# Self and cross attention: turning the probabilities on VectorE in 32x32 squares instead of on TensorE

## The chip, the cores and the metric

The kernel runs on one core of a Trainium2 chip. Its engines are TensorE (PE in the profile; PEld is its weight load), VectorE (DVE), ScalarE (ACT), GpSimd (POOL) and SyncE (SP). They run beside each other and wait for one another by semaphores. The metric is the device time of one launch in microseconds; less is better.

## The reference, cut to what matters

128 sequences of 64 tokens with 160 channels go through three parts: a small cross attention with 20 heads of 8 channels ("ip" in the profile), a transformer block whose self and cross attention have 20 heads of 64 channels (the two stages "att"), and a gated feed-forward ("ff"). The change touches the two stages of the second part:

```python
def _attention(x, ctx, wq, wk, wv, wo, bo):
    q = (x @ wq).reshape(B, N, HEADS, DHEAD).transpose(0, 2, 1, 3)
    k = (ctx @ wk).reshape(B, M, HEADS, DHEAD).transpose(0, 2, 1, 3)
    v = (ctx @ wv).reshape(B, M, HEADS, DHEAD).transpose(0, 2, 1, 3)
    sim = jnp.einsum('bhid,bhjd->bhij', q, k) * SCALE
    attn = jax.nn.softmax(sim, axis=-1)
    out = jnp.einsum('bhij,bhjd->bhid', attn, v)
    return out.transpose(0, 2, 1, 3).reshape(B, N, INNER) @ wo + bo

n = _layer_norm(x, ln1_g, ln1_b)
x = x + _attention(n, n, ...)          # self: keys and values from n
n = _layer_norm(x, ln2_g, ln2_b)
x = x + _attention(n, context, ...)    # cross: keys and values from the context
```

Here N = M = 64, 20 heads of 64 channels, all in float32.

## The kernel before, in words

The 8192 tokens are 16 groups of 512 (8 sequences). A stage runs its 16 groups one after the other, and the second stage follows the first in the same loop. A group is ten units (loop variable s, 0 to 9). A unit is 128 columns of the projections, which is two heads: queries (project_queries), keys (project_keys) and a part of the values (project_values), each four matmuls of 512 columns (six for keys and values in cross attention) into one PSUM bank, from which ScalarE copies it to SBUF. Two units make a quad (w, 0 to 4): four heads by eight sequences, 32 score matrices of 64x64, which lie in one tile of 128 rows x 1024.

A quad's chain: score (L754 on, 32 small matmuls, two records each in the trace); on VectorE the maximum (L234) and the shift (L241); on ScalarE the exponential (L262); on VectorE the sum (L251) and the inverse (L258); on GpSimd the multiplication by it (L275). The probabilities then have queries on rows, but the product with the values needs keys on rows: TensorE turns them with eight 128x128 transposes (L286), four to a unit, into the bank `turned`, and ScalarE copies each half to `probT` (L269). Then times_values (the value products, L783) and two copies of its result to SBUF (output, L631). Three tiles `e` rotate between the shift and the transposes.

All engines work in order, and the order is written out by hand, unit by unit, in one `body` (or loop) per engine. In an even unit 2x, TensorE runs the scores of quad x-1 and the value products of quad x-3; indices below zero mean quads of the group before. TensorE's order in a unit is: queries, [an output projection in units 5, 6, 7], scores, value products, keys, four transposes, [another output projection in unit 5], values. Unit 0 begins with the transposes of the normalised input (turn), has its queries after the scores and its value products after the queries.

The output projection (project_out, L795) of the group before works through four tiles of 128 tokens in units 5 (two of them), 6 and 7. It has a single bank, so each waits for VectorE's add (L466) of the one before. VectorE's order is: in even units maximum and shift of one quad, in odd units sum and inverse of the same quad; besides these, the split of the normalised input (rest_lo, L447 and L450) in unit 0, which project_queries waits for, statistics of the next group in units 2 and 3, its normalisation (L409) in units 5 and 6, and the adds in units 5, 6 and 7, where the first add comes after the sum and the inverse of unit 5. In cross attention VectorE also splits the context in unit 0 (L681).

Two PSUM banks take the three projections in turn, so the keys of a unit wait until the values of the unit before are copied, and the values until the queries of the same unit are.

Of the kernel before, what the change touches and what calls it, by code (L numbers as in the profile page):

```python
# [33 lines left out]

# [7 lines left out]
ACT = mybir.ActivationFunctionType  # L42
# [148 lines left out]
class QuadSoftmax:  # L191
# [4 lines left out]

    def __init__(self, nc, ctx, tag):
# [11 lines left out]
        self.turned = pb("turned")  # L209
        self.y = pb("y")  # L210
        self.proj = [pb(f"proj{i}") for i in range(2)]
# [4 lines left out]
        self.probT = sb("probT", [P, 2, 4, 2, 64])  # L216
# [7 lines left out]
        self.transposed = sem("transposed")  # L224
        self.copied = sem("copied")
# [38 lines left out]
    def copy(self, act, g, w, z):  # L264
        g1, w1 = before(g, w, 1)
        act.wait_ge(self.transposed, 2 * (g * QUADS + w) + z + 1)
        if real(g1):
            act.wait_ge(self.valued, g1 * QUADS + w1 + 1)
        act.activation(self.probT[:, z, :, :, :].rearrange("p k c i -> p (k c i)"), self.turned[:], ACT.Copy)\  # L269
           .then_inc(self.copied, 1)  # L270

# [6 lines left out]
    def transpose(self, pe, identity, g, w, z):  # L278
        n = 2 * (g * QUADS + w) + z
        pe.wait_ge(self.normed, g * QUADS + w + 1)  # L280
        if n > 0:
            pe.wait_ge(self.copied, n)
        for k in range(4):
            r, t = divmod(k, 2)
            first = 4 * z + 2 * t
            last = pe.transpose(self.turned[:, k * P:(k + 1) * P],  # L286
                                self.e[w % 3][:, r, first:first + 2, :].rearrange("p q j -> p (q j)"), identity[:])
        last.then_inc(self.transposed, 1)
# [180 lines left out]
def attention(nc, loads, ln, self_ctx, ff_ctx, self_w, cross_w, ff_matrices, x1, x2, x3, ctx_dram, identity, wos, bos, early,  # L469
# [9 lines left out]
    with ExitStack() as ctx:  # L479
# [45 lines left out]
        c_bank = [sm.y[:], sm.proj[1][:]]  # L525
        x_bank = [sm.proj[0], sm.turned]
# [70 lines left out]
        def _(act):  # L597
            def queries_in(g, s):
                g0, n = last_scored(g, s)
                act.wait_ge(q_out, g * UNITS + s + 1)  # L600
                if real(g0):
                    act.wait_ge(sm.scored, n)
                act.activation(queries[s % RING][:], sm.proj[s % 2][:], ACT.Copy).then_inc(q_in, 1)  # L603

            def keys_in(g, s):
# [4 lines left out]
                act.activation(keys[s % RING][:], sm.proj[(s + 1) % 2][:], ACT.Copy).then_inc(k_in, 1)  # L610

            def values_in(g, s):
                act.wait_ge(v_out, g * UNITS + s + 1)
                if real(g - 1):
# [4 lines left out]
                               sm.proj[s % 2][:].rearrange("p (t c) -> p t c", c=n), ACT.Copy).then_inc(v_in, 1)  # L619
# [15 lines left out]
            def body(g, stage, m, front, tail):  # L635
                for s in range(UNITS):
                    x, late = divmod(s, 2)
                    one, two, three = (front if x >= n else tail for n in (1, 2, 3))
# [6 lines left out]
                    if front:  # L645
                        queries_in(g, s)
                    if not late and three:
# [3 lines left out]
                    if s == 7 and front:  # L651
                        output(g, 0, 1)
                    if front:
                        keys_in(g, s)
                    if two:
                        sm.copy(act, *before(g, x, 2), late)
# [9 lines left out]
        def _(dve):  # L666
            def body(g, stage, m, front, tail):
                for s in range(UNITS):
                    x, late = divmod(s, 2)
                    one = front if x >= 1 else tail  # L670
# [30 lines left out]
        def _(pe):  # L701
            def project_queries(g, u):
                cols, bank = slice(u * P, (u + 1) * P), sm.proj[u % 2]
# [3 lines left out]
                else:  # L707
                    pe.wait_ge(k_in, g * UNITS + u)
# [9 lines left out]
            def project_keys(g, u):  # L718
                cols, bank = slice(u * P, (u + 1) * P), sm.proj[(u + 1) % 2]
# [947 lines left out]
```

## Time and profile before

| | |
|---|---|
| median of 3 runs (lowest to highest) | 2759.62 us (2755.65 to 2760.92) |
| the profiled execution: time, and span from its first to its last instruction | 2757.03 us, 2755.2 us |
| busy, share of the span: TensorE / VectorE / ScalarE / GpSimd | 97% / 51% / 54% / 30% |
| turning on TensorE: 1280 transposes, mean 273 ns, overlapping | 192.7 us busy |
| ScalarE's copies of the turned probabilities: 320 of 596 ns | 190.6 us busy |
| score matmuls, first and last start | 513.1 us, 2453.7 us |

The scores run from 513 to 2454 us, so self and cross attention take some 1940 us of the span; the rest is the ip part before and the feed-forward behind. In the page of the profile the busy time of an engine is added up over its instructions; TensorE's matmuls overlap each other, so 97% doesn't mean that it works at its peak. In a timeline a row begins with the start in us and the duration in us; the brackets at the end hold the idle time of the engine before it and what ended it.

### The profile page before, as it was taken

The numbers are of one execution on the slowest core, as the hardware profiler recorded it, in microseconds if no ns is written. First come the engines' busy times: TensorE is split into PE (matmuls) and PEld (weight loads), VectorE is DVE, ScalarE is ACT, GpSimd is POOL, SyncE is SP. The second block draws the span as 40 slices with busy tenths as digits, with TensorE's granted clock in tenths as the row PEclk, the third lists the DMA queues.
The fourth block names the chain that finished last, engine by engine and source line by source line (L and its number), as shares of the span: only waits on it lengthen the run. The fifth ranks groups of instructions, "written<-read, shape, count | busy, mean of one in ns | idle before, by whom it ended". The sixth has DMA issues, their size and how long they took to land. (4 is left out here: it accounts for less than half of the span.)

```text
span 2755.2 us, 91619 instructions
## 1 busy us (share of the span) xinstructions
PE 2670.6 (97%) x39168; PEld 2248.2 (82%) x39168; DVE 1415.6 (51%) x2289; ACT 1479.5 (54%) x2638; POOL 824.2 (30%) x584
## 2 busy tenths in 40 slices
PE   7989999899999999999999999999999999989999
PEld 5767777678888888888888888888888888877887
DVE  6997877554444444444545434444444344425554
ACT  6666666556556655666555555555555555532222
POOL 3434434323223232322222222222222222223343
PEclk9999999999999999999999999999999999999999
DMA  2222121210000000100111010000100000002211
GB/s 72 70 68 68 46 68 39 70 40 17 16 19 28 16 16 16 30 16 16 30 42 49 24 33 24 28 24 24 31 24 24 24 24 24 16 12 62 59 58 53
DMA packets 132911, 97.97 MB, mean 36 GB/s; under 512 B 5088, under 2 KB 132576, under 8 KB 132576
## 3 DMA queue, kind: packets, MB, share of 16 engines
q1 hardware_dynamic: 123936, 82.97, 10.3%
q10 hardware_dynamic: 8640, 9.70, 1.2%
q8 instruction: 311, 5.10, 0.7%
q14 instruction: 24, 0.20, 0.0%
HBM read 71.69 MB, written 20.97 MB: 34 GB/s over the span
## 5 line engine op out<-in xcount | busy, mean ns | idle before, releaser
L275 POOL TENSOR_TENSOR att_sm_e<-att_sm_e,att_sm_inverse 128x1024 f32<-128x1024 f32 x160 | 304.8, 1905 | 1437.8 <-DVE att_sm_inverse L258 1437.8
L251 DVE TENSOR_REDUCE att_sm_total<-att_sm_e 128x16 f32<-128x1024 f32 x160 | 195.0, 1219 | 391.1 <-ACT att_sm_e L262 391.0
L795 PE MATMUL att_sm_y<-att_wo,att_outs 128*128 128x160 f32 x2560 | 370.7, 300 | 5.2 <-DVE ln_xo L466 4.4
L795 PEld LDWEIGHTS att_sm_y<-att_wo,att_outs 128*128 128x128 f32 x2560 | 359.8, 191 | 15.0 <-issue 6.3
L631 ACT ACTIVATE att_outs<-att_sm_out 128x512 f32<-128x512 f32 x320 | 177.4, 596 | 340.2 <-PE att_sm_out L783 291.1
L234 DVE TENSOR_REDUCE att_sm_top<-att_sm_scores 128x16 f32<-128x1024 f32 x160 | 195.6, 1223 | 294.8 <-PE att_sm_scores L764 294.2
L618 ACT ACTIVATE att_values<-att_sm_proj 128x512 f32<-128x512 f32 x320 | 191.6, 599 | 253.9 <-PE att_sm_proj L749 253.9
L610 ACT ACTIVATE att_keys<-att_sm_proj 128x512 f32<-128x512 f32 x320 | 191.3, 598 | 176.0 <-PE att_sm_proj L733 175.3
L603 ACT ACTIVATE att_queries<-att_sm_proj 128x512 f32<-128x512 f32 x320 | 189.7, 593 | 93.2 <-PE att_sm_proj L715 93.2
L241 DVE TENSOR_TENSOR att_sm_e<-att_sm_scores,att_sm_top 128x1024 f32<-128x1024 f32 x160 | 195.9, 1224 | 19.4
L764 PEld LDWEIGHTS att_sm_scores<-att_keys,att_queries 64*64 64x64 f32 x10240 | 163.9, 135 | 45.7 <-issue 45.5
L286 PEld LDWEIGHTS att_sm_turned<-identity_sb,att_sm_e 128*128 128x128 f32 x1280 | 159.5, 140 | 48.6 <-issue 2.6
L286 PE MATMUL att_sm_turned<-identity_sb,att_sm_e 128*128 128x128 f32 x1280 | 192.7, 273 | 3.9 <-ACT att_sm_probT L269 2.0
L269 ACT ACTIVATE att_sm_probT<-att_sm_turned 128x512 f32<-128x512 f32 x320 | 190.6, 596 | 3.1 <-PE att_sm_turned L286 3.1
L764 PE MATMUL att_sm_scores<-att_keys,att_queries 64*64 64x64 f32 x10240 | 185.8, 221 | 0.0
L783 PE MATMUL att_sm_out<-att_sm_probT,att_values 64*64 64x64 f32 x10240 | 183.3, 220 | 2.0 <-ACT att_sm_probT L269 1.5
L783 PEld LDWEIGHTS att_sm_out<-att_sm_probT,att_values 64*64 64x64 f32 x10240 | 167.5, 136 | 12.8 <-issue 10.3
L466 DVE TENSOR_TENSOR ln_xo<-att_sm_y,ln_xr 128x160 f32<-128x160 f32 x128 | 41.1, 321 | 264.9 <-PE att_sm_y L795 264.9
L262 ACT ACTIVATE att_sm_e<-att_sm_e 128x1024 f32<-128x1024 f32 x160 | 168.0, 1050 | 1.4 <-DVE att_sm_e L241 1.4
L934 ACT ACTIVATE ff_gate<-ff_gate_p,ff_b_sb 128x512 f32<-128x512 f32 x80 | 55.0, 688 | 176.9 <-PE ff_gate_p L994 176.9
L1233 ACT ACTIVATE ip_probT<-ip_turned 128x512 f32<-128x512 f32 x160 | 96.0, 600 | 64.3 <-PE ip_turned L1474 64.2
L1309 DVE TENSOR_REDUCE ip_top<-ip_scores 128x16 f32<-128x1024 f32 x80 | 97.7, 1221 | 50.0 <-PE ip_scores L1462 49.4
(180 smaller groups left out, 5772.9 us busy)
## 6 DMA issues: line engine op xcount, KB each, us to landing
x<-ln_xo SPq DMA_DIRECT2D x48, 320.0 KB, 2.4
ln_x<-x SPq DMA_DIRECT2D x48, 320.0 KB, 2.9
ln_xr<-x SPq DMA_DIRECT2D x48, 320.0 KB, 3.1
ip_c_x<-in_ctx SPq DMA_DIRECT2D x16, 512.0 KB, 4.8
att_c_x<-in_ctx SPq DMA_DIRECT2D x16, 512.0 KB, 4.0
ip_x<-in_x SPq DMA_DIRECT2D x16, 320.0 KB, 5.6
ln_xr<-in_x SPq DMA_DIRECT2D x16, 320.0 KB, 3.5
out<-ln_xo SPq DMA_DIRECT2D x16, 320.0 KB, 2.4
```

What stands on the lines that cost most here:

```text
L234: dve.tensor_reduce(self.top[:], self.scored_keys(), axis=AX.X, op=ALU.max).then_inc(self.topped, 1)
L241: dve.tensor_tensor(self.e[w % 3][:].rearrange("p r q j -> p (r q) j"), self.scores[:].rearrange("p r (q j) -> p (r q) j", j=64), self.top ...
L251: dve.tensor_reduce(self.total[:], self.e[w % 3][:], axis=AX.X, op=ALU.add).then_inc(self.summed, 1)
L269: act.activation(self.probT[:, z, :, :, :].rearrange("p k c i -> p (k c i)"), self.turned[:], ACT.Copy)\
L275: pool.tensor_tensor(e, e, self.inverse[:].rearrange("p r q -> p (r q)").unsqueeze(2).broadcast_to([P, 16, 64]), ALU.mult).then_inc(self.n ...
L286: last = pe.transpose(self.turned[:, k * P:(k + 1) * P], self.e[w % 3][:, r, first:first + 2, :].rearrange("p q j -> p (q j)"), identity[:])
L603: act.activation(queries[s % RING][:], sm.proj[s % 2][:], ACT.Copy).then_inc(q_in, 1)
L610: act.activation(keys[s % RING][:], sm.proj[(s + 1) % 2][:], ACT.Copy).then_inc(k_in, 1)
L618: act.activation(values[:, t0:t0 + len(pieces), c0:c0 + n], sm.proj[s % 2][:].rearrange("p (t c) -> p t c", c=n), ACT.Copy).then_inc(v_in, 1)
L764: end = pe.matmul(sm.scores[c * 64:(c + 1) * 64, r, tokens], queries[(2 * w + c) % RING][rows, tokens], keys[(2 * w + c) % RING][rows, tok ...
L783: end = pe.matmul(sm.out[c * 64:(c + 1) * 64, b, col:col + 64], values[rows, 2 * z + t, head * 64:(head + 1) * 64], sm.probT[rows, z, k, c ...
L795: end = pe.matmul(sm.y[:, 0:DIM], outs[:, 2 * w + z, block], wo_sb[:, u, :], start=u == 0, stop=u == UNITS - 1)
```

## The change

The transposes on TensorE and the two copies on ScalarE go, with the bank `turned` and the tile `probT`. VectorE gets `square`: one transpose instruction over the whole tile, which turns every 32x32 square where it stands (within its quarter of the 128 rows), and, after a wait for this first one, four more of 32 rows x 512, which turn the squares off the diagonal of each 64x64 matrix a second time, from one row quarter into the other, into the tile `placed`. There is one such tile, so a square also waits until the value products of the quad before are done. VectorE runs it in even units, after the maximum and the shift of the next quad; value products wait for it.

The score matrices are laid out in another order over rows and columns, so that the two halves of a 64-token matrix lie in adjacent row quarters. Queries, keys and values get a bank each (`turned` becomes the third). The value products in units 2, 4, 6 and 8 move from before the keys to behind them, and ScalarE's outputs from before the key copy to behind it.

```diff
@@ QuadSoftmax
-        self.turned = pb("turned")
-        self.proj = [pb(f"proj{i}") for i in range(2)]
+        self.proj = [pb(f"proj{i}") for i in range(3)]
-        self.probT = sb("probT", [P, 2, 4, 2, 64])
+        self.placed = sb("placed", [P, 2, 16, 32])
@@ shift
-        g3, w3 = (g, w - 3) if w >= 3 else (g - 1, w if w == 2 else w + 3)
+        g2, w2 = before(g, w, 2)
-        if real(g3):
-            dve.wait_ge(self.transposed, 2 * (g3 * QUADS + w3) + 2)
+        if real(g2):
+            dve.wait_ge(self.squared, g2 * QUADS + w2 + 1)
@@ copy and transpose go; new:
+    def square(self, dve, g, w):
+        n = g * QUADS + w
+        dve.wait_ge(self.normed, n + 1)
+        if real(before(g, w, 1)[0]):
+            dve.wait_ge(self.valued, n)
+        e = self.e[w % 3][:].rearrange("p r q (h j) -> p (r q) h j", h=2)
+        dve.transpose(self.placed[:].rearrange("p h n i -> p n h i"), e).then_inc(self.whole, 1)
+        dve.wait_ge(self.whole, n + 1)
+        for b in range(2):
+            for i in range(2):
+                to, here = 64 * b + 32 * (1 - i), 64 * b + 32 * i
+                last = dve.transpose(self.placed[to:to + 32, i, :, :], e[here:here + 32, :, 1 - i, :])
+        last.then_inc(self.squared, 1)
...
@@ scalar: body
-                    if not late and three:
-                        output(*before(g, x, 3), 0)
...
                     if front:
                         keys_in(g, s)
-                    if two:
-                        sm.copy(act, *before(g, x, 2), late)
+                    if not late and three:
+                        output(*before(g, x, 3), 0)
+                        if x != 3:
+                            output(*before(g, x, 3), 1)
@@ vector: body
                     if not late and one:
                         sm.maximum(dve, *before(g, x, 1))
                         sm.shift(dve, *before(g, x, 1))
+                    if not late and two:
+                        sm.square(dve, *before(g, x, 2))
                     if late and one:
                         sm.add_up(dve, *before(g, x, 1))
@@ tensor: waits of the projections
-                    pe.wait_ge(k_in, g * UNITS + u)
+                    pe.wait_ge(q_in, g * UNITS + u)
...
-                if g + u > 0:
-                    pe.wait_ge(v_in, g * UNITS + u)
+                if u == 0:
+                    pe.wait_ge(ln.split, 2 * (g + ln.normed) + 2)
+                else:
+                    pe.wait_ge(k_in, g * UNITS + u)
...
-                pe.wait_ge(q_in, g * UNITS + s + 1)
+                if s == 0 and g >= GROUPS:
+                    pe.wait_ge(c_split, 2 * (g - GROUPS) + 2)
+                elif g + s > 0:
+                    pe.wait_ge(v_in, g * UNITS + s)
@@ tensor: score
-                for q in range(8):
-                    tokens = slice(q * 64, (q + 1) * 64)
-                    for c in range(2):
+                for c, t in itertools.product(range(2), range(4)):
+                    place = slice((4 * c + t) * 64, (4 * c + t + 1) * 64)
+                    for b in range(2):
+                        tokens = slice((2 * t + b) * 64, (2 * t + b + 1) * 64)
...
-                            end = pe.matmul(sm.scores[c * 64:(c + 1) * 64, r, tokens],
+                            end = pe.matmul(sm.scores[b * 64:(b + 1) * 64, r, place],
@@ tensor: times_values
-                pe.wait_ge(sm.copied, 2 * (g * QUADS + w) + 2)
+                pe.wait_ge(sm.squared, g * QUADS + w + 1)
...
-                                                 sm.probT[rows, z, k, c, :], start=True, stop=True)
+                                                 sm.placed[rows, :, 8 * r + 4 * c + 2 * z + t, :], start=True, stop=True)
@@ tensor: order of a unit
-                    if not late and three:
+                    if s == 0 and tail:
                         times_values(*before(g, x, 3))
                     if front:
                         project_keys(g, s)
-                    if two:
-                        sm.transpose(pe, identity, *before(g, x, 2), late)
+                    if s in (2, 4, 6, 8) and three:
+                        times_values(*before(g, x, 3))
```

## Rows read from the trace of the kernel before

**Rows 1.** Page, busy us (share of the span) x instructions of each engine.

```profile
PE 2670.6 (97%) x39168; PEld 2248.2 (82%) x39168; DVE 1415.6 (51%) x2289; ACT 1479.5 (54%) x2638; POOL 824.2 (30%) x584
```

**Rows 2.** Waits of TensorE: us in total, times, longest.

```profile
PE att_sm_y L795 <- DVE ln_xo L466: 4.4, 6, 1.0
```

**Rows 3.** Timeline of TensorE, self attention, unit 1: start us, us, operation.

```profile
842.99 0.49 PE L733 MATMUL att_sm_proj<-ln_hi,self_w_hi 128*128 128x512 f32 x1
843.33 0.39 PE L733 MATMUL att_sm_proj<-ln_hi,self_w_lo 128*128 128x512 f32 x1
...
843.78 0.39 PE L733 MATMUL att_sm_proj<-ln_hi,self_w_rem 128*128 128x512 f32 x1
...
844.42 0.50 PE L749 MATMUL att_sm_proj<-self_w_hi,ln_hi 128*128 128x512 f32 x1
844.75 0.39 PE L749 MATMUL att_sm_proj<-self_w_hi,ln_lo 128*128 128x512 f32 x1
```

**Rows 4.** The same timeline: units 0 (836 to 840) and 2 (846 to 849).

```profile
836.32 1.16 PE L764 MATMUL att_sm_scores<-att_keys,att_queries 64*64 64x64 f32 x64
...
837.75 0.39 PE L715 MATMUL att_sm_proj<-ln_hi,self_w_lo 128*128 128x512 f32 x1
...
838.21 0.43 PE L715 MATMUL att_sm_proj<-ln_hi,self_w_rem 128*128 128x512 f32 x1
...
840.00 0.39 PE L733 MATMUL att_sm_proj<-ln_hi,self_w_lo 128*128 128x512 f32 x1
...
846.15 0.40 PE L715 MATMUL att_sm_proj<-ln_hi,self_w_rem 128*128 128x512 f32 x1
846.48 1.16 PE L764 MATMUL att_sm_scores<-att_keys,att_queries 64*64 64x64 f32 x64
...
848.84 0.39 PE L733 MATMUL att_sm_proj<-ln_hi,self_w_lo 128*128 128x512 f32 x1
```

**Rows 5.** Timeline of VectorE, the same self-attention group, and the next boundary.

```profile
847.71 1.23 DVE L234 TENSOR_REDUCE att_sm_top<-att_sm_scores 128x16 f32<-128x1024 f32 x1 [2.20 <-PE att_sm_scores L764]
849.07 1.22 DVE L241 TENSOR_TENSOR att_sm_e<-att_sm_scores,att_sm_top 128x1024 f32<-128x1024 f32 x1
850.22 0.32 DVE L389 BATCH_NORM_STATS2 ln_stats<-ln_x 128x6 f32<-128x160 f32 x1
...
851.00 0.18 DVE L393 BATCH_NORM_AGGREGATE ln_mv<-ln_stats 128x2 f32<-128x6 f32 x1
...
852.68 1.22 DVE L251 TENSOR_REDUCE att_sm_total<-att_sm_e 128x16 f32<-128x1024 f32 x1 [1.50 <-ACT att_sm_e L262]
853.93 0.25 DVE L258 RECIPROCAL att_sm_inverse<-att_sm_total 128x16 f32<-128x16 f32 x1
...
863.68 0.32 DVE L466 TENSOR_TENSOR ln_xo<-att_sm_y,ln_xr 128x160 f32<-128x160 f32 x1 [0.73 <-PE att_sm_y L795]
...
892.58 0.69 DVE L447 TENSOR_TENSOR ln_lo<-att_sm_proj,ln_hi 128x512 fp32r<-128x512 f32 x1 [1.38 <-ACT ln_hi L441]
```

**Rows 6.** Timeline of VectorE, ip part: two 32-row subtractions in different row quarters.

```profile
142.32 0.98 DVE L167 TENSOR_TENSOR self_w_rem<-ip_stage,self_w_rem 32x320 fp32r<-32x320 f32 x2
```

**Rows 7.** Page, groups on the same tile on other engines: count, busy us, mean ns, idle.

```profile
L275 POOL TENSOR_TENSOR att_sm_e<-att_sm_e,att_sm_inverse 128x1024 f32<-128x1024 f32 x160 | 304.8, 1905 | 1437.8 <-DVE att_sm_inverse L258 1437.8
...
L262 ACT ACTIVATE att_sm_e<-att_sm_e 128x1024 f32<-128x1024 f32 x160 | 168.0, 1050 | 1.4 <-DVE att_sm_e L241 1.4
```

**Rows 8.** Timeline of TensorE's weight loads, self (846 to 884) and cross (1874 on).

```profile
846.47 1.02 PEld L764 LDWEIGHTS att_sm_scores<-att_keys,att_queries 64*64 64x64 f32 x64 [0.37 <-issue]
...
864.56 2.75 PEld L795 LDWEIGHTS att_sm_y<-att_wo,att_outs 128*128 128x128 f32 x20
...
883.47 1.02 PEld L764 LDWEIGHTS att_sm_scores<-att_keys,att_queries 64*64 64x64 f32 x64 [0.37 <-issue]
...
1874.10 1.02 PEld L764 LDWEIGHTS att_sm_scores<-att_keys,att_queries 64*64 64x64 f32 x64 [0.35 <-issue]
...
1895.36 2.75 PEld L795 LDWEIGHTS att_sm_y<-att_wo,att_outs 128*128 128x128 f32 x20
```

More of the change, by code:

```diff
@@ L33 @@
 from contextlib import ExitStack
+import itertools
 import numpy as np
@@ L223, in __init__ @@
         self.normed = sem("normed")
-        self.transposed = sem("transposed")
-        self.copied = sem("copied")
+        self.squared = sem("squared")
+        self.whole = sem("whole")
         self.valued = sem("valued")
@@ L262, in exponential @@
         act.activation(self.e[w % 3][:], self.e[w % 3][:], ACT.Exp, scale=scale).then_inc(self.exped, 1)
[L264 to L270, printed above, removed]
     def normalise(self, pool, g, w):
@@ L276, in normalise @@
                            ALU.mult).then_inc(self.normed, 1)
[L278 to L288, printed above, removed]
+    def square(self, dve, g, w):
[11 more added lines that the diff above has]
+        last.then_inc(self.squared, 1)
 def over_stages(engine, body):
@@ L524, in attention @@
         c_split = sem("c_split")
-        c_bank = [sm.y[:], sm.proj[1][:]]
-        x_bank = [sm.proj[0], sm.turned]
+        c_bank = [sm.y[:], sm.proj[2][:]]
+        x_bank = [sm.proj[0], sm.proj[1]]
         v_slots = [[(t, 0, 512)] for t in range(TILES)] + [[(t, 512, 512)] for t in range(TILES)] \
@@ L602, in queries_in @@
                     act.wait_ge(sm.scored, n)
-                act.activation(queries[s % RING][:], sm.proj[s % 2][:], ACT.Copy).then_inc(q_in, 1)
+                act.activation(queries[s % RING][:], sm.proj[0][:], ACT.Copy).then_inc(q_in, 1)
             def keys_in(g, s):
@@ L609, in keys_in @@
                     act.wait_ge(sm.scored, n)
-                act.activation(keys[s % RING][:], sm.proj[(s + 1) % 2][:], ACT.Copy).then_inc(k_in, 1)
+                act.activation(keys[s % RING][:], sm.proj[1][:], ACT.Copy).then_inc(k_in, 1)
             def values_in(g, s):
@@ L637, in body @@
                     x, late = divmod(s, 2)
-                    one, two, three = (front if x >= n else tail for n in (1, 2, 3))
+                    one, three = (front if x >= n else tail for n in (1, 3))
                     if s == 0 and front:
@@ L646, in body @@
                         queries_in(g, s)
+                    if s == 7 and front:
+                        output(g, 0, 1)
+                    if front:
+                        keys_in(g, s)
                     if not late and three:
@@ L650, in body @@
                             output(*before(g, x, 3), 1)
[L651 to L654, printed above, removed]
-                    if two:
-                        sm.copy(act, *before(g, x, 2), late)
                     if front:
@@ L669, in body @@
                     x, late = divmod(s, 2)
-                    one = front if x >= 1 else tail
+                    one, two = (front if x >= n else tail for n in (1, 2))
                     splitters[stage].at(m, s, lambda n: splitters[stage].rest_lo(dve, n), behind=1)
@@ L702, in project_queries @@
             def project_queries(g, u):
-                cols, bank = slice(u * P, (u + 1) * P), sm.proj[u % 2]
+                cols, bank = slice(u * P, (u + 1) * P), sm.proj[0]
                 if u == 0:
@@ L718, in project_keys @@
             def project_keys(g, u):
-                cols, bank = slice(u * P, (u + 1) * P), sm.proj[(u + 1) % 2]
+                cols, bank = slice(u * P, (u + 1) * P), sm.proj[1]
                 k_hi, k_lo, k_rem = weights[g // GROUPS][1]
-                if g + u > 0:
-                    pe.wait_ge(v_in, g * UNITS + u)
+                if u == 0:
+                    pe.wait_ge(ln.split, 2 * (g + ln.normed) + 2)
+                else:
+                    pe.wait_ge(k_in, g * UNITS + u)
                 if g >= GROUPS and u == 0:
@@ L748, in project_values @@
                     for k, (w, moving) in enumerate(parts):
-                        end = pe.matmul(sm.proj[s % 2][:, i * n:(i + 1) * n], w, moving,
+                        end = pe.matmul(sm.proj[2][:, i * n:(i + 1) * n], w, moving,
                                          start=k == 0, stop=k == len(parts) - 1)
@@ L801, in turn @@
                 if real(g - 1):
-                    if part == 0:
-                        pe.wait_ge(k_in, g * UNITS)
-                    else:
-                        pe.wait_ge(sm.copied, 2 * (g * QUADS - 2))
+                    pe.wait_ge(k_in if part else q_in, g * UNITS)
                 ln.transpose(pe, identity, x_bank, g, part)
@@ L823, in _ @@
                     x, late = divmod(s, 2)
-                    one, two, three = (front if x >= n else tail for n in (1, 2, 3))
+                    one, three = (front if x >= n else tail for n in (1, 3))
                     if s == 0 and front:
```

2 lines of the change are left out of this document (1 added, 1 removed).

## The prediction

> **What bounds the kernel now.** I read the busy shares first. The reader is to see that TensorE is busy 97% of the span and VectorE 51% [rows 1]: the removed work is TensorE's, the added work VectorE's. The chain of waits says little here, as it covers only the last tenth of the span. The list of waits shows that the output projection has waited 4.4 us in all for VectorE's adds [rows 2]; this wait comes back below. Then the timeline, TensorE first, then VectorE of the same group of 512 tokens. There a TensorE operation's price is not its duration (they overlap) but the distance between the starts of its neighbours: two 512-column matmuls in a row start 0.23 us apart (837.75 and 838.21 are two such steps, [rows 4]).
>
> **TensorE, what goes.** Each unit has four transposes between the key and the value projection. In unit 1 the last key matmul starts at 843.78, the first value matmul at 844.42, the next at 844.75 [rows 3]: 0.97 us where 0.46 would stand without them, so 0.51. I read the same spacings in all ten units of this group: 0.44 to 0.51, and 0.45 in the cross stage. The third projection bank also takes away a small wait of the key projection for the value copy: 842.99 to 843.33 is 0.34 instead of 0.23 [rows 3], 0.11 in unit 1 and 0.06 in units 3 and 9 together.
>
> **TensorE, what the move costs.** In units 2, 4, 6 and 8 scores and value products (probabilities times values) now run back to back; the change puts the key projection between them. Joined, they take 2.69 us from the last query matmul (846.15) to the second key matmul (848.84). Unit 0 shows each by itself: the value products 838.21 to 840.00, 1.79; the scores 836.32 to 837.75, 1.43, plus 0.33 to enter them (846.15 to 846.48), 1.76 [rows 4]. Less the 0.46 that the two neighbours need anyway: 1.33 + 1.30 alone against 2.23 joined, so parting them costs 0.40. Those four units gain 0.45 - 0.40 = 0.05 each. Per group: six other units 2.84, bank waits 0.17, four units 0.2: **3.2 us saved in self attention, 3.05 in cross attention** (six times 0.45).
>
> **ScalarE** loses two copies a quad. It ends nothing now (its share is 54%, [rows 1]) and its outputs, moved behind the key copy, are wanted two matmul blocks later (value and query projection, 1.8 us), so I cost both at nothing; if the outputs came late, the first output projection of the next group would.
>
> **VectorE, what comes.** Per quad one 128x1024 pass, a wait for its own semaphore, and four passes of 32 partitions x 512 elements that read one row quarter and write another. The trace has no VectorE transpose. Nearest rows: the sum over the same SBUF tile, 1.22 us for 1024 elements (852.68, [rows 5]); and two 32x320 subtractions in different row quarters, back to back, 0.98 for both [rows 6], 0.49 each, so neither narrow tiles nor short ones overlap. The line through both gives 0.69 for 512. The wait for an own result is 0.13 (the maximum ends at 848.94, the shift starts at 849.07). Square = 1.22 + 0.14 + 4 x 0.69 + 0.06 of gaps = **4.2 us**, 640 us busy over 160 quads. From below: a pass at ScalarE's rate (1.05 for the same tile) makes it 3.6; from above: at GpSimd's (1.905) 6.4 [rows 7]. I take 4.2, since both of its rows are VectorE's own.
> The Trainium skill ("VectorE: DVE Perf Modes", section "The three transpose paths") gives 311 ns for a 128x128 bf16 transpose on VectorE. An estimate from that page: 0.02 us more per pass than the line above, a square of 4.3, and some 8 us more in all.
>
> **Where VectorE is late.** It works in order, and the square stands between the shift of one quad and the sum of the same quad. Behind it wait the adds, whose results free the single bank of the output projection, and the split of the normalised input, which the next group's queries need.
> - *Second output projection (unit 5).* From the first score weight load of unit 2 (846.47, [rows 8]): maximum at 1.24, shift done at 3.82, square to 8.0, two statistics 0.96 (850.22 to 851.18) to 9.0, sum and inverse 1.50 (852.68 to 854.18) to 10.5, two statistics to 11.4, maximum and shift to 14.0 (the scores are long there), square to 18.2, sum and inverse to 19.7, the first add (0.32) to 20.1 [rows 5]. TensorE now gets to that projection 864.56 - 846.47 = 18.1 after the same load [rows 8], and saves 0.05 + 0.54 + 0.05 + 0.44 of it: 17.0. So it waits **3.1 us in every self group**. Today the add is done 0.56 before it is wanted (864.00 against 864.56).
> - *Group boundary.* From the score load of unit 8 (883.47, [rows 8]) to the first split (892.58, [rows 5]) 9.1 us go by; less the saved 0.05 + 0.52, VectorE is wanted at 8.5. It is free at 3.82 + 4.2 + 1.5 = 9.5: **1.0 us late** in self attention.
> - *Cross attention.* Key and value projection have two more matmuls each. The same stretch is 1895.36 - 1874.10 = 21.3 [rows 8], less 1.0: 20.3. VectorE's path is 20.1, plus some 0.1, because the single tile of turned probabilities is free only when the previous quad's value products are done: by the spacings of [rows 4] some 3.95 after the score load (scores 1.1, keys 1.5, value products 1.35), against 3.82. So within 0.1 of being on time. At the boundary it has 1.84 (eight matmuls) more than in self attention and is not late.
> Behind the adds VectorE waits for TensorE again (the third add, then unit 6's scores), so nothing carries over. Value products find their square done 2 us or more ahead everywhere. GpSimd's multiplication (1.9 us after the inverse) is done before its square starts: in unit 4 at 12.7 against 14.0.
>
> **Sum.** Self attention: 15 groups x (-3.2 + 3.1 + 1.0 = +0.9) = +13.5, and -2 for the first group, which has no output projection. Cross attention: 16 x -3.05 = -49, +1 late. Together -36.5. The profiled execution took 2757.0 (span 2755.2 and 1.8 around it): 2720.5 by it. The median of the runs shown lies 2.6 above that execution, so **2723 us**. Per us that a square takes more or less than 4.2 the sum moves by 15 x 3 + 16 x 2 = 77 us (two squares ahead of the projection, in self one ahead of the boundary; downwards in self alone).
>
> **Rivals.**
> - *A, slower: VectorE's path to the first add becomes the bound.* One mechanism, the wait at the second output projection, priced by the square; it decides from 4.2 + 36/77 = 4.7 us. At 5.2 the time is 2800, at GpSimd's rate (6.4) self attention loses 7.5 a group, cross 1.4 and 1.3 more at its boundary: about 2910. For it: the transpose's rate stands in no row, and five passes multiply any excess. Against it: every VectorE pass here on one tile runs along one line. Chance 0.35. The Trainium skill speaks for this case (same page, "Rules for kernel authors": TensorE for a 128x128 transpose if PSUM will do as its target); the rows agree as far as 0.9 us of TensorE a quad stands against 4.2 of VectorE.
> - *B, no lateness.* If a transpose moved two elements in a step (1024 elements in 0.69, 512 in 0.42), the square would take 2.6, and both waits would vanish: -3.2 x 15 - 2 - 49 = -99, 2661. For it: single-input work could use a faster path. Against: the sum has a single input too and takes 1.22. Chance 0.09.
> - *C, parting scores and value products costs nothing:* 0.40 x 4 x 32 = 51 us better, 2672. For it: a part of the entry is put down to issue (0.37 before the load at 846.47, [rows 8]) and may go with other waits. Against: unit 0's blocks, which wait for other things, show it too. Chance 0.09.
> - *Forecast:* 0.47.
>
> **How the numbers follow.** About 0.2% (5.5 us) is what a measurement of this kernel can tell from no change. 0.06 of the forecast and 0.03 of A lie within it. Faster 0.41 + 0.18 = 0.59, same 0.09, slower 0.32. The likeliest case by itself runs from 2693 (square 3.6: in self attention 1.9 and 0.4 late) to 2750. The range for eight in ten goes from 2660 (B) to 2800 (A at 5.2); A's far end and a gain beyond B are left out.
>
> **What would show it.** Right: the wide transpose at 1.22 us and the narrow ones at 0.69; VectorE some 640 us busier, ScalarE 190 less; TensorE idle before the output projection on the adds for some 45 us in all, and some 15 before the query projection on the split, both in self attention alone; a self group a little longer than now, a cross group 3 us shorter; an entry gap ahead of the value products in every quad instead of one in five. Wrong: narrow transposes of 0.8 us and more (A), of 0.45 (B), or value products that enter and leave in less than 1.3 us (C).

## The result, and the profile after

The changed kernel takes 2737.11 us (median of 4 runs, 2736.53 to 2742.46); the kernel before, in the same series, 2759.88 (2755.65 to 2760.92). The ratio is 0.9925, with a 95% interval of 0.9907 to 0.9942: faster, by 23 us, where the prediction had said 2723. The time lies inside the stated range (2660 to 2800) and inside that of the likeliest case (2693 to 2750). The profiled execution of after took 2742.5 us, 14.5 less than that of before, where the prediction's sum says 36.5 less. So in these two executions the sum misses 22 us, and the sections below look for these. By the medians it misses 14: the execution profiled of after was the slowest of its four, 5.4 above their median, and that of before lay 2.9 below the median of before. No trace shows what made that one run slower.

The page of after opens with busy us, share of the span and instructions of each engine (compare [rows 1]):

```profile
PE 2596.0 (95%) x37888; PEld 2149.9 (78%) x37888; DVE 2064.9 (75%) x3089; ACT 1315.4 (48%) x2318; POOL 826.1 (30%) x584
...
L284 DVE STREAM_TRANSPOSE att_sm_placed<-att_sm_e 32x512 f32<-32x512 f32 x640 | 449.8, 703 | 12.1
...
L279 DVE STREAM_TRANSPOSE att_sm_placed<-att_sm_e 128x1024 f32<-128x1024 f32 x160 | 198.2, 1239 | 19.0 <-PE att_sm_out L786 17.0
```

The change does what it says: 1280 matmul records less on TensorE, 800 instructions and 649 us more on VectorE, 164 us less on ScalarE. The last is not the 190 forecast, because the page counts time once where instructions of an engine overlap (it does not add them up): ScalarE's instructions of before sum to 1638 us, and the page has 1479.5. The last two rows are the new passes (busy us in all, then mean ns). TensorE's share of the span has fallen although it is still the busiest engine; it now waits. Its waits (us in total, times, longest), against [rows 2]:

```profile
PE att_sm_y L798 <- DVE ln_xo L463: 44.9, 22, 5.6
PE att_sm_proj L712 <- DVE ln_lo L444: 19.6, 17, 4.2
PE att_sm_out L786 <- DVE att_sm_placed L284: 11.4, 2, 5.7
```

The first two rows are the two waits that the prediction names: the output projection on the adds (4.4 us before) and the query projection on the split of the normalised input (4.3 before). The third it rules out: it has the value products find their square done 2 us or more ahead everywhere.

The time by stage, from the starts of each group's first input transpose (before, after): self attention 894.7 and 924.6 us (forecast +11.5, measured **+29.9**); the first fifteen groups of cross attention 989.7 and 945.8 (15 times -3.05 and +1 make -44.75, measured **-43.9**); the last cross group up to the feed-forward part 96.7 and 97.4 (forecast -3.05, measured **+0.7**). These three misses, 18.4, 0.8 and 3.8, are the 22, give or take the 1 us that lies in the parts the change does not touch. The starts of self and of cross attention, before and after, in TensorE's timeline:

```profile
502.55 1.09 PE L435 MATMUL att_sm_proj<-identity_sb,ln_n 128*128 128x128 f32 x4 [1.46 <-PEq L1019]
1397.24 0.60 PE L435 MATMUL att_sm_proj<-identity_sb,ln_n 128*128 128x128 f32 x4
...
502.25 1.09 PE L432 MATMUL att_sm_proj<-identity_sb,ln_n 128*128 128x128 f32 x4 [1.46 <-PEq L1019]
1426.80 1.04 PE L432 MATMUL att_sm_proj<-identity_sb,ln_n 128*128 128x128 f32 x8
```

So the question is self attention. Its groups, before and after: group 0 44.2 and 45.2; group 1 64.0 and 70.4; the thirteen groups 2 to 14 728.7 and 747.2 in all; group 15 57.7 and 61.7.

VectorE in one such group of after (start us, us, operation; compare [rows 5]):

```profile
805.05 1.23 DVE L279 STREAM_TRANSPOSE att_sm_placed<-att_sm_e 128x1024 f32<-128x1024 f32 x1
806.32 2.85 DVE L284 STREAM_TRANSPOSE att_sm_placed<-att_sm_e 32x512 f32<-32x512 f32 x4
...
810.10 1.20 DVE L252 TENSOR_REDUCE att_sm_total<-att_sm_e 128x16 f32<-128x1024 f32 x1
...
814.74 1.23 DVE L279 STREAM_TRANSPOSE att_sm_placed<-att_sm_e 128x1024 f32<-128x1024 f32 x1
816.01 2.85 DVE L284 STREAM_TRANSPOSE att_sm_placed<-att_sm_e 32x512 f32<-32x512 f32 x4
818.89 1.22 DVE L252 TENSOR_REDUCE att_sm_total<-att_sm_e 128x16 f32<-128x1024 f32 x1
820.14 0.25 DVE L259 RECIPROCAL att_sm_inverse<-att_sm_total 128x16 f32<-128x16 f32 x1
820.45 0.32 DVE L463 TENSOR_TENSOR ln_xo<-att_sm_y,ln_xr 128x160 f32<-128x160 f32 x1
```

A square takes 4.12 us, from 805.05 to 809.17. Two of them stand ahead of the add that the second output projection waits for. TensorE at that place, in this group and in the next:

```profile
818.27 0.40 PE L732 MATMUL att_sm_proj<-ln_hi,self_w_rem 128*128 128x512 f32 x1
820.92 2.96 PE L798 MATMUL att_sm_y<-att_wo,att_outs 128*128 128x160 f32 x20 [2.25 <-DVE ln_xo L463]
823.60 0.50 PE L751 MATMUL att_sm_proj<-self_w_hi,ln_hi 128*128 128x512 f32 x1
...
874.42 0.40 PE L732 MATMUL att_sm_proj<-ln_hi,self_w_rem 128*128 128x512 f32 x1
877.07 4.59 PE L798 MATMUL att_sm_y<-att_wo,att_outs 128*128 128x160 f32 x20 [2.25 <-DVE ln_xo L463]
881.39 0.50 PE L751 MATMUL att_sm_proj<-self_w_hi,ln_hi 128*128 128x512 f32 x1
```

Both wait 2.25 us. But the same twenty matmuls then take 2.68 us to the next operation in the first group and 4.32 in the second: 1.64 more. The table of stretches tells why (us; busy us and instructions of PE, PEld, DVE, ACT, POOL; granted clock; DMA share; GB/s):

```profile
819.00:824.00 5.00, 3.08 (x22) 3.07 (x23) 3.75 (x6) 0.30 (x1) 1.90 (x1) 1.00 0.00 0
875.00:880.00 5.00, 2.93 (x11) 2.96 (x12) 3.78 (x6) 0.46 (x1) 1.90 (x1) 0.70 0.01 3
520.00:1380.00 860.00, 801.48 (x12677) 667.84 (x12676) 695.37 (x1007) 421.14 (x714) 244.33 (x165) 0.97 0.08 22
1400.00:2390.00 990.00, 984.65 (x14307) 829.42 (x14306) 755.25 (x1091) 465.36 (x782) 256.40 (x173) 1.00 0.10 29
```

In the second group the granted clock drops after the wait, to the lower of its two levels (1.2 instead of 2.4 GHz) for a part of the stretch: its mean there is 0.70, and over self attention 0.97, where before had 1.00 in the same stretch. In ten of the thirteen groups 2 to 14 the projection takes 3.96 to 4.36 us, and each of these groups lasts 57.8. In groups 2, 5 and 14 it takes 2.68 or 2.69, and they last 56.8, 56.1 and 56.1, about as long as before (56.7 for group 2, 55.9 to 56.3 for the others).

### The profile page after: what moved, and what is told of

The parts are those of the page before. It is cut to its first block and busy times, and to the rows that moved or that the text cites. A ratio compares the mean times of both kernels' runs of the same rounds, so it can differ in the third digit from the quotient of the medians.

```text
span 2740.7 us, 88828 instructions
## 1 busy us (share of the span) xinstructions
PE 2596.0 (95%) x37888; PEld 2149.9 (78%) x37888; DVE 2064.9 (75%) x3089; ACT 1315.4 (48%) x2318; POOL 826.1 (30%) x584
## 5 line engine op out<-in xcount | busy, mean ns | idle before, releaser
L284 DVE STREAM_TRANSPOSE att_sm_placed<-att_sm_e 32x512 f32<-32x512 f32 x640 | 449.8, 703 | 12.1
L798 PE MATMUL att_sm_y<-att_wo,att_outs 128*128 128x160 f32 x2560 | 392.5, 311 | 45.6 <-DVE ln_xo L463 44.9
L798 PEld LDWEIGHTS att_sm_y<-att_wo,att_outs 128*128 128x128 f32 x2560 | 380.3, 199 | 63.8 <-issue 53.7
L786 PEld LDWEIGHTS att_sm_out<-att_sm_placed,att_values 64*64 64x64 f32 x10240 | 166.4, 136 | 67.8 <-issue 56.0
L279 DVE STREAM_TRANSPOSE att_sm_placed<-att_sm_e 128x1024 f32<-128x1024 f32 x160 | 198.2, 1239 | 19.0 <-PE att_sm_out L786 17.0
L786 PE MATMUL att_sm_out<-att_sm_placed,att_values 64*64 64x64 f32 x10240 | 188.4, 223 | 11.4 <-DVE att_sm_placed L284 11.4
L958 DVE SCALAR_TENSOR_TENSOR ff_hidden<-ff_a,ff_b_sb,ff_gate 128x512 f32<-128x512 f32 x80 | 59.9, 750 | 78.6 <-PE ff_a L994 78.3
```

What stands on the lines that cost most here:

```text
L279: dve.transpose(self.placed[:].rearrange("p h n i -> p n h i"), e).then_inc(self.whole, 1)
L284: last = dve.transpose(self.placed[to:to + 32, i, :, :], e[here:here + 32, :, 1 - i, :])
L786: end = pe.matmul(sm.out[c * 64:(c + 1) * 64, b, col:col + 64], values[rows, 2 * z + t, head * 64:(head + 1) * 64], sm.placed[rows, :, 8 * ...
L798: end = pe.matmul(sm.y[:, 0:DIM], outs[:, 2 * w + z, block], wo_sb[:, u, :], start=u == 0, stop=u == UNITS - 1)
```

## The experiments

The kernel before, timed beside them, took 2758.9 us with the first four and 2758.4 with the others; after is the 2737.11 of above. The theory: self attention loses what it gains because VectorE reaches the first add and the split late, and then once more because TensorE's clock falls after the wait. Rivals: the removed transposes give TensorE less than 3.2 us; the joined blocks cost more than 0.40 to part; the fall of the clock comes from something other than the idle time. "Group" below is the distance between the starts of two groups' first transposes, in the groups that repeat.

**1. Only the wide transpose.** The off-diagonal squares are not swapped, so the value products read wrong blocks there; TensorE's work is the same.

```
-        dve.transpose(self.placed[:].rearrange("p h n i -> p n h i"), e).then_inc(self.whole, 1)
-        dve.wait_ge(self.whole, n + 1)
-        for b in range(2):
-            for i in range(2):
-                to, here = 64 * b + 32 * (1 - i), 64 * b + 32 * i
-                last = dve.transpose(self.placed[to:to + 32, i, :, :], e[here:here + 32, :, 1 - i, :])
-        last.then_inc(self.squared, 1)
+        dve.transpose(self.placed[:].rearrange("p h n i -> p n h i"), e).then_inc(self.squared, 1)
```

> The changed kernel with the wide transpose alone; the four narrow ones are left out, so the squares off the diagonal stay wrong. Theory (the loss in self attention is VectorE coming late, and nothing else): a square takes 1.2 us instead of 4.1, no wait on the adds or the split is left, a self group falls from 57.8 to 52.7 us (55.9 before, less 3.2), a cross group stays at 62.7, and the granted clock in self attention goes back to 1.00: 2757 - 99 = about 2660 us. Rival (TensorE saves less than 3.2 us a group, and the longer self groups come from its own new order): self groups stay at 56 us or more, about 2715 or more.

Measured: 2651.22 us (2647.39 to 2658.21), ratio 0.9609 [0.9583, 0.9635]. Groups of 52.7 us in self attention, 62.7 in cross, granted clock 1.00, and the wait for the adds is back at its old size. TensorE's row of the waits, then the table of stretches:

```profile
PE att_sm_y L792 <- DVE ln_xo L457: 4.4, 6, 1.0
```

```profile
620.00:1360.00 740.00, 738.72 (x11931) 619.00 (x11930) 443.73 (x666) 393.02 (x664) 228.00 (x154) 1.00 0.09 24
```

So TensorE's part of the sum stands: 56.1 less 3.2 is 52.9, and 52.7 was measured. The whole loss in self attention hangs on VectorE's 2.85 us per quad: its first group, too, takes 42.0 here, 2.2 less than before. In the cross groups that repeat the four narrow passes cost nothing (62.7 with and without), as forecast; the last cross group takes 92.5, in after 97.4.

**2. Value products back in front of the key projection** (joined to the scores again in four units, as before).

```
-                    if s == 0 and tail:
+                    if not late and three:
                         times_values(*before(g, x, 3))
...
-                    if s in (2, 4, 6, 8) and three:
-                        times_values(*before(g, x, 3))
```

> The changed kernel with the value products back in front of the keys, joined to the scores, in units 2, 4, 6 and 8. Theory (parting them costs 0.40 us each): a cross group saves 1.6 us of TensorE, of which some 0.6 is lost again to the first add, 62.7 to about 61.7; in self attention TensorE saves 1.6 but reaches the second output projection 0.8 and the boundary 0.4 earlier, where it only waits longer: 57.8 to 57.4. Together about 2737 - 22 = 2715 us. Rival (parting costs nothing, or the value products in front find their square not done): 2737 or more.

Measured: 2721.18 (2714.91 to 2724.15), ratio 0.9862 [0.9838, 0.9885]. Cross groups of 61.3: 1.4 less, **0.35 for each parting** where the prediction had 0.40; the lateness in cross attention that the expectation allowed for did not show. Self attention keeps less of it, as TensorE only comes earlier to the same adds: groups of 57.5, every third one of 55.8, and its waits for them grow (the same row of the waits as above, 44.9 in after):

```profile
PE att_sm_y L798 <- DVE ln_xo L463: 53.8, 22, 6.0
```

**3. The first add ahead of the sum and the inverse** of unit 5, on VectorE.

```
+                    if s == 5 and tail:
+                        ln.add(dve, sm.y, g - 1, 0)
...
-                    if s in (5, 7) and tail:
-                        ln.add(dve, sm.y, g - 1, {5: 0, 7: 3}[s])
+                    if s == 7 and tail:
+                        ln.add(dve, sm.y, g - 1, 3)
```

> The changed kernel with the first add of unit 5 in front of the sum and the inverse on VectorE, nothing else. Theory (the second output projection waits 2.4 us for this add, and behind that wait TensorE runs at the lower clock and takes 1.6 us more in most groups): the add comes 1.5 us earlier, the wait falls to 0.9 us, and the clock stays at 1.00: a self group 57.8 to about 54.7, cross groups stay: about 2737 - 40 = 2697 us. If the clock falls all the same: 2737 - 22 = 2715. Rival (the longer self groups come from the boundary or from something else): 2732 to 2737.

Measured: 2699.27 (2693.25 to 2705.98), ratio 0.9786 [0.9759, 0.9813]. All groups that repeat take 54.6 us, the clock in self attention is 1.00, and TensorE's wait ahead of the projection is 0.69 in the timeline (compare the 2.25 above); the list of waits follows:

```profile
805.59 2.96 PE L800 MATMUL att_sm_y<-att_wo,att_outs 128*128 128x160 f32 x20 [0.69 <-DVE ln_xo L463]
```

```profile
PE att_sm_y L800 <- DVE ln_xo L463: 20.6, 21, 4.3
PE att_sm_proj L714 <- DVE ln_lo L444: 19.6, 17, 4.2
```

The group shrinks by 3.2, from 57.8, though the wait shrinks by 1.56 alone. The other 1.64 is the time at the lower clock, which a wait of 0.69 does not bring.

**4. Experiments 2 and 3 together.**

> Both: value products back in front of the keys, and the first add in front of the sum. Theory: in cross attention the add is now in time, so all 1.6 us are kept, 62.7 to 61.1; in self attention the wait for the add is 2.4 + 0.8 - 1.5 = 1.7 us and the boundary 0.4 more: 57.8 to some 54.3 if the clock stays: about 2737 - 26 - 46 = 2665 us, and 2683 if it falls. Rival (the two edits do not add up, because VectorE is the bound of a group in self attention): 2690 or more.

Measured: 2672.81 (2669.55 to 2675.61), ratio 0.9687 [0.9668, 0.9706]. Cross 61.3, self 54.2. Both gains add up in cross attention; in self attention the second gives 0.4 of its 1.4, as the two waits grow (29.1 and 24.5 us).

**5. The next stage's weight splits on GpSimd.** In groups 1 and 15 of self attention (and of cross) the low parts of the next stage's weights are split on VectorE. VectorE's timeline of after, group 1, shows them among the squares:

```profile
550.45 2.59 DVE L168 TENSOR_TENSOR cross_w_rem<-cross_stage,cross_w_rem 32x320 fp32r<-32x320 f32 x2
...
565.74 2.60 DVE L168 TENSOR_TENSOR cross_w_rem<-cross_stage,cross_w_rem 32x320 fp32r<-32x320 f32 x2
...
578.44 1.58 DVE L171 TENSOR_TENSOR cross_w_lo<-cross_stage,cross_w_hi 128x320 fp32r<-128x320 f32 x1
```

The edit moves those of the third row's kind; the 32-row pieces stay. Each piece now waits for the one before, as two engines share them (first two lines of the edit); the next two are GpSimd's, the rest VectorE's.

```
+        if n > 0:
+            dve.wait_ge(self.loads.split, self.first + n)
...
+                    splitters[stage].at(m, s, lambda n: splitters[stage].jobs[n][2] is not None
+                                        and splitters[stage].rest_lo(pool, n), behind=1)
...
-                    splitters[stage].at(m, s, lambda n: splitters[stage].rest_lo(dve, n), behind=1)
+                    splitters[stage].at(m, s, lambda n: splitters[stage].jobs[n][2] is None
+                                        and splitters[stage].rest_lo(dve, n), behind=1)
```

> The changed kernel with the low parts of the next stage's weights (full 128-row pieces, ten steps in groups 1 and 15 of each stage) computed on GpSimd instead of VectorE; the 32-row pieces stay. Theory (in groups 1 and 15 of self attention and in group 1 of cross attention these pieces lie on VectorE's path beside the squares, which the sum left out): group 1 of self falls from 70.3 to some 66, group 15 from 61.7 to some 58, group 1 of cross from 66.4 to some 65, the others stay at 57.8 and 62.7: about 2737 - 9 = 2728 us. Rival (those groups are long because their weights' loads and copies are): 2735 to 2738.

Measured: 2740.10 (2729.98 to 2741.49), ratio 0.9921 [0.9889, 0.9952]: no faster than the change itself, a miss. The two groups in question do lose what was expected, 70.4 to 65.3 and 61.7 to 57.7. But two more groups have the fall of the clock (twelve of thirteen, groups 2 to 14 are 4.0 longer together), and the first cross group with splits is 1.8 longer; this one varies from 63.8 to 69.6 in runs that leave it alone. In total inconclusive; that the splits lengthen these two groups is shown.

**6. The wait filled with work.** Nine spare matmuls, into a bank that is free, stand ahead of the second output projection in self attention.

```
+            def spare(g):
+                v_hi = weights[0][2][0]
+                pe.wait_ge(v_in, g * UNITS + 5)
+                for _ in range(9):
+                    pe.matmul(sm.proj[2][:], ln.hi[:, 0, 0:P], v_hi[:, 0, 0:512], start=True, stop=True)
...
                     if s == 5 and tail:
+                        if 0 < g < GROUPS:
+                            spare(g)
                         project_out(g - 1, 1)
```

> The changed kernel with nine spare matmuls of 512 columns (0.23 us each, their result is overwritten by the values) on TensorE ahead of the second output projection in self attention, where it idles 2.4 us for the add. Theory (the lower clock that follows comes from that idle time): the granted clock stays at 1.00, the projection takes 2.7 us in every group, and the eleven groups of 57.8 us fall to 56.2, although TensorE does more work and is no earlier at anything: about 2737 - 18 = 2719 us. Rival (the clock falls for another reason, say the row of small matmuls before): groups stay at 57.8 us, 2737 or more.

Measured: 2726.81 (2716.79 to 2729.88), ratio 0.9871 [0.984, 0.9903]. VectorE's passes and their order are those of after; TensorE still may not go on before the add. With the gap filled the projection takes 2.69 us to the next operation, every group that repeats 56.1 us, and the clock stays up (the timeline of TensorE, L759 being the spare matmuls, and the table of stretches):

```profile
815.34 2.27 PE L759 MATMUL att_sm_proj<-self_w_hi,ln_hi 128*128 128x512 f32 x9
817.75 2.95 PE L804 MATMUL att_sm_y<-att_wo,att_outs 128*128 128x160 f32 x20
820.44 0.50 PE L751 MATMUL att_sm_proj<-self_w_hi,ln_hi 128*128 128x512 f32 x1
```

```profile
620.00:1360.00 740.00, 725.15 (x11357) 602.55 (x11349) 607.19 (x885) 372.08 (x625) 213.75 (x144) 1.00 0.07 20
```

So without the idle time ahead of the projection the fall does not come, and the kernel gets faster by work that it does not need. It is 8 us above the expected 2719: in the profiled executions self attention is 19.1 shorter than in after, and the rest, which the edit does not touch, 6.4 longer.

**7. Experiment 4, and the split ahead of unit 9's sum and inverse.**

```
+                    if s == 0 and tail:
+                        sm.add_up(dve, *before(g, x, 2))
+                        sm.invert(dve, *before(g, x, 2))
...
-                    if late and one:
+                    if late and one and s != 9:
```

> Both edits of the earlier run (value products in front, first add in front; 2672.8 us) and on VectorE the sum and the inverse of unit 9 moved behind the split of the next group's input. Theory (at the boundary TensorE waits for the split behind the square, the sum and the inverse): 1.4 us less in each self group, 54.2 to 52.8, cross groups stay at 61.3: about 2673 - 20 = 2653 us. Rival (the later sum makes its own square late and TensorE waits there instead): 2670 or more.

Measured: 2675.52 (2671.97 to 2680.81), ratio 0.9704 [0.9678, 0.973], no better than experiment 4: a miss of 22 us. The wait at the boundary is gone (24.5 us to 4.3), the one for the add has taken it over (some 2.0 us in most groups), and behind it the clock falls in five of the thirteen groups: 55.5 us against 53.8, and a mean clock of 0.99 from 620 to 1360. TensorE's waits:

```profile
PE att_sm_y L803 <- DVE ln_xo L463: 39.1, 22, 4.6
...
PE att_sm_proj L717 <- DVE ln_lo L444: 4.3, 3, 2.0
```

VectorE's path from the boundary to the add had not become shorter; TensorE only came to it sooner.

**8. The lot.** Experiment 7, the second output projection one block later (behind the value projection of unit 5 instead of ahead of it), and experiment 5.

```
-                    if s == 5 and tail:
-                        project_out(g - 1, 1)
...
+                    if s == 5 and tail:
+                        project_out(g - 1, 1)
```

> All of it: value products in front, first add in front, split in front of the sum, the second output projection behind the values of unit 5, full low parts on GpSimd. Theory: self groups lose what is left of the wait for the add (0.6 to 1 us) and the boundary, 54.2 to some 52; cross groups 61.3; the long groups some 8 us less in all: 2673 - 14 x 2.2 - 8 = about 2634 us. Rival (VectorE, some 47 us busy in a self group, is the bound whatever the order): 2655 or more.

Measured: 2638.89 (2632.98 to 2641.31), ratio 0.9558 [0.9531, 0.9585]: 98 us faster than the change, 119 faster than before beside it. All groups that repeat take 53.0 in self attention and 61.3 in cross; group 1 59.1 and group 15 53.1; the clock is 1.00. What the two new edits gave apart from each other was not run. The page's first rows, and the waits for the adds:

```profile
PE 2537.5 (96%) x37888; PEld 2128.2 (81%) x37888; DVE 2034.8 (77%) x3065; ACT 1287.5 (49%) x2318; POOL 845.6 (32%) x608
```

```profile
PE att_sm_y L808 <- DVE ln_xo L465: 14.9, 16, 1.1
```

## Why the sum was off by 22 us, and where the prediction held

*What goes from TensorE, 3.2 and 3.05 us a group:* right. Cross attention shows it bare (65.8 to 62.7, 3.1) and experiment 1 does in self attention. (The bracket behind the 3.05, six times 0.45, gives 2.7; the rest of the 3.05 is the bank waits, 0.17, and the four units, 0.2.)

*What parting costs, 0.40:* 0.35 by experiment 2. Rival C (nothing) is out.

*ScalarE at nothing:* TensorE's waits for ScalarE's query copies are 3.3 us in all before and 3.2 after, and the first output projections, which would have shown late outputs, wait for none but the last of the stage, as before.

*The square, 4.2:* 4.12. The wide pass is 1.23 (forecast 1.22), the four narrow ones 2.85 in a row (4 x 0.69 and gaps: 2.82); the wait for VectorE's own semaphore is 0.04, not 0.14. Rivals A's slower and B's faster transpose are out. The Trainium skill ("VectorE: DVE Perf Modes", section "The three transpose paths") has 311 ns for a 128x128 bf16 transpose on VectorE; the line through the two means of after (1239 ns at 1024 elements, 703 at 512) gives an estimate of 0.30 us at 128, so the trace, in f32, agrees with this estimate.

*The wait for the first add, 3.1 a group:* the right wait at the right place, over-sized. Measured 2.25: the add ends 19.35 us after unit 2's scores begin (820.77 less 801.42), not 20.1, for the squares are 0.08 shorter each and the passes around them 0.6 in all; and TensorE is ready for it at 17.25, not 17.0.

*The boundary, 1.0:* 0.85 us, in the timeline of TensorE in after:

```profile
847.40 1.16 PE L767 MATMUL att_sm_scores<-att_keys,att_queries 64*64 64x64 f32 x64
849.41 0.50 PE L712 MATMUL att_sm_proj<-ln_hi,self_w_hi 128*128 128x512 f32 x1 [0.85 <-DVE ln_lo L444]
```

Together -3.2 + 2.25 + 0.85 is -0.1 where the prediction had +0.9; the three groups without a fall of the clock (0.1 to 0.3 longer than before) agree within 0.4: up to here the sum errs on the slow side.

*The sum over self attention:* **this is the step that failed.** It counts a wait as the time until it ends, and takes fifteen groups as alike. Missing are:
- *The lower clock behind the wait*: some 1.67 us in ten of thirteen groups, 16.7 us in all. Experiments 3 (a shorter wait) and 6 (the same schedule, the gap filled) show it from both sides. The trace of before could have said so: at the end of its cross stage TensorE waits several times in a row, and the next twenty matmuls take 4.49 us instead of 2.96, at a mean granted clock of 0.64 from 2467 to 2472 (its timeline of TensorE).

```profile
2464.84 1.99 PE L783 MATMUL att_sm_out<-att_sm_probT,att_values 64*64 64x64 f32 x64 [0.69 <-ACT att_sm_probT L269]
2467.54 4.49 PE L795 MATMUL att_sm_y<-att_wo,att_outs 128*128 128x160 f32 x20 [0.72 <-ACT att_outs L631]
2472.54 2.96 PE L795 MATMUL att_sm_y<-att_wo,att_outs 128*128 128x160 f32 x20 [0.51 <-DVE ln_xo L466]
```

- *The weight splits in groups 1 and 15*: these groups grow by 6.4 and 4.0 us, 8.6 more than at 0.9 each. VectorE's path was laid out in a group without splits; [rows 6] stand in the prediction as a price for narrow passes alone, though pairs like these lie on the same path. The second output projection waits 5.65 us in group 1 and 4.33 in group 15, and the lower clock follows both. Experiment 5 took 5.1 and 4.0 us out of these groups by moving a part of the splits. TensorE in group 1 of after:

```profile
588.72 5.39 PE L798 MATMUL att_sm_y<-att_wo,att_outs 128*128 128x160 f32 x20 [5.65 <-DVE ln_xo L463]
```

- *The first group*: 1.0 longer, not 2 shorter. Experiment 1 has it 2.2 shorter, so this hangs on the narrow passes; by which wait is not shown.

Against these 16.7, 8.6 and 3 us stand the waits of the groups 2 to 14: without the clock they grew by 1.8 us in all instead of 13 x 0.9, so 9.9 less. Together 18.4, the miss of self attention. That the total missed by no more than it did is in part luck, as the over-sized waits paid for some of what was left out.

*Cross attention on time:* right for the groups that repeat. At its end two squares stand on the path with nothing beside them (the third wait above, 11.4 us in all; 5.6 in experiment 1), and the last group gains nothing: 3.8 us that the sum lacked.

*Rival A* ("VectorE's path to the first add becomes the bound") is half right: not by the price of a square, from which it was to decide, but TensorE does wait for that path in every self-attention group behind the first, and with the splits and the clock it takes back the whole gain of TensorE there. On the rule that it takes from the Trainium skill ("VectorE: DVE Perf Modes", section "Rules for kernel authors": TensorE for a 128x128 transpose if PSUM will do as its target): after as it stands gained 23 us by departing from it, while experiment 8 shows VectorE's transposes 119 us ahead once VectorE's order is mended. For this kernel the measurement decides against the rule. The same order was not tried with the transposes on TensorE; before waits 4.4 us in all for the adds and 4.3 for the split, so these two waits leave it little to gain.

*What would show it:* the adds' wait was forecast at some 45 us (44.9) and the split's at some 15 (19.6). That the first one fits is luck, errors that cancel: 3.1 in fifteen groups against 2.25 in thirteen, 5.65 and 4.33 in the two with splits, 1.9 at other adds of these two, and 3.8 in cross attention, where it had none. The entry gap ahead of the value products did come: on the page their weight loads have 56.0 us of idle time put down to issue, 10.3 before.

## What to carry to other kernels

An idle stretch ahead of TensorE is priced with what comes after it: look in the trace of before for the same operation behind a long wait and behind none, and put the difference into the sum. When work goes to an in-order engine, lay out its path in each kind of group, those with a second job among them. And see first what the late result can overtake: moving one 0.3 us add ahead of 1.5 us of other work (experiment 3) gave 38 us, more than the whole change, while shortening one of two waits in a row only fed the other (experiment 7).

## What the runs showed of the hardware

The same wait of 2.25 us is followed by 2.68 us of matmuls in one group and by 4.32 in another. The length of the wait alone does not decide: in experiment 7 a wait of 2.0 us is followed by either, and in group 1 of experiment 6 one of 3.55 us by 2.69. What does decide the runs don't show.

VectorE's time for some operations differs between places in the same run. The pair of L406 takes 2.16 us in one place and 0.64 in another; in the first GpSimd multiplies at the same time, in the second it does not. These are VectorE's and GpSimd's rows of experiment 7:

```profile
803.74 2.16 DVE L406 TENSOR_SCALAR ln_x<-ln_x,ln_mv,ln_rstd 128x160 f32<-128x160 f32 x2
817.80 0.64 DVE L406 TENSOR_SCALAR ln_x<-ln_x,ln_mv,ln_rstd 128x160 f32<-128x160 f32 x2
...
803.90 1.90 POOL L268 TENSOR_TENSOR att_sm_e<-att_sm_e,att_sm_inverse 128x1024 f32<-128x1024 f32 x1 [5.87 <-DVE att_sm_inverse L259]
819.93 1.91 POOL L268 TENSOR_TENSOR att_sm_e<-att_sm_e,att_sm_inverse 128x1024 f32<-128x1024 f32 x1 [14.12 <-DVE att_sm_inverse L259]
```

The pair of 32x320 subtractions does the same: 0.98 us in [rows 6], 2.59 in after at 550.45, where GpSimd multiplies from 550.50. In the first case above VectorE's pair ends 0.1 us behind the multiplication (805.90 and 805.80). In before as in after 32 of the 192 instructions of the kind in L406 lie beside it: these all take 1.1 us or more, the other 160 less than 0.4. In after the 32 take 1.82 us in the mean, 1.22 before. No run took GpSimd's multiplication away, so that it is the cause is argued, not shown.
